# Four graph layers on one core: gathers that wait per block, row sums moved off GpSimd, a longer list with its own shares, and five changes of order

## The chip, the cores and the metric
One Trainium2 chip, one core. The time is the device time of one launch in microseconds, lower is better; the median of several runs is compared.

## The reference
Four residual layers over one graph of 2708 nodes with 128 features; each ends in a layer norm of x plus the layer's output. adj is 2708 x 2708, sparse (about eight weighted neighbours per row beside the diagonal, weights 0.05 to 1).

```python
# layer 0: attention with one score per column, over signed adj
hw = x @ W; e = leaky_relu((pos @ hw) @ a1 + (neg @ hw) @ a2)   # pos = adj > 0
out0 = (softmax(where(adj > 0, e, -9e15), axis=1) * adj) @ hw
# layer 1: relu(Dinv (adj + I) Dinv (x W1^T + b1)), D = row sums of adj + I
# layer 2: attention with e - 1e9 * (1 - adj): the largest weight of a row wins
# layer 3:
s = x @ msg_w[:, :D].T; d = x @ msg_w[:, D:].T
messages = gelu(s[:, None] + d[None] + msg_b)
agg = einsum('ijd,ij->id', messages, adj)
h = gelu(concat([x, agg]) @ upd_w.T + upd_b) + x
out3 = layernorm(h) * ln_w + ln_b
```

## The kernel before
Rows are cut into 22 blocks of 128 (the last has 20), columns of adj^T into six chunks of 512 (CH = 6). adj^T is read three times as 22 blocks of 1.354 MB into a ring of eight slots (`ring`), by SyncE's DMA queue; adj itself is read once as 22 blocks into two slots (`rows`), four of them by SyncE, the rest by GpSimd's queue.

**First pass (e).** ScalarE takes the Sign of each ring block as bf16 (`binT`); TensorE multiplies it by `u3`, three bf16 parts of hw @ a and a column of ones, with `u3` as the weights (4 columns) and 512 columns moving. The result, 4 x 2708, is copied out and turned by 22 small matmuls against `sel` into a score per row (`zd`, `ee`). GpSimd adds every ring block into `S` (L927), whose column sums are later the row sums of adj; a slot is loaded again when both Sign (`c_sg`) and sum (`o_S`) are done. A short chain between VectorE, TensorE and ScalarE gives the weights `wts` and their bf16 parts `w3`.

**Layer-0 pass.** From block 21 down: `share0` (fp32, six chunks into six PSUM banks) and `weight_sums` from the Sign again. The last seven blocks (TAIL) go chunk by chunk, with the epilogue (transposes, norm, projection by W1, scaling by `dinv`) behind each chunk in a software pipeline of ten steps (SLOTS). Blocks 0 to 7 lie in the ring already and are multiplied for layer 1 while the epilogue runs (`shares1_until`).

**Extraction.** VectorE meanwhile finds in each block of adj rows the eight largest of each of eight segments, then the eight largest of all (`T8`, `TOP` = 8) and their places; GpSimd turns places into node numbers (`IX`, `look`). Neighbours beyond the eighth go to `edges`. `EARLY` and `AHEAD` say how many blocks are extracted ahead of the scores and ahead of layer 0's epilogue.

**Layer-1 pass.** The remaining ring blocks, then `tail1` chunk by chunk with an epilogue that ends in `near2f`. ScalarE applies Relu to each block to count negatives (`c_neg`).

**Layer 2.** One gather per block from `near2f` (`G2`), norm by groups (GROUPS2), transposes, and pd3 = x3 @ wd, stored as `near3`.

**Layer 3.** Blocks go in pairs (NG3 = 11). Per pair GpSimd issues CAP gathers of listed neighbours (`Go`) and TOP per block (`G3`), each 128 rows of 512 bytes. The list: rows with more than TOP neighbours put them into CAP x 128 entries per pair, by matmuls of 0/1 matrices `M` (`rows_to_list`, `lists`, `take_list`), and come back by `A` (`list_to_rows`). VectorE adds own shares (`before_gelu`), ScalarE applies Gelu, VectorE weights and sums (`aggregate`), TensorE transposes into PSUM, ScalarE copies, TensorE multiplies (`new_features`), ScalarE applies Gelu (`features`), VectorE norms twice (`update`). Every gather waits for its predecessor:

```python
k = next(gathers)
if k:
    pool.wait_ge(o_g, k)
pool.indirect_dma_start(..., engine_sem=o_g).then_inc(signal, 16)
```

All orders are written out by hand, engine by engine. A separate general path runs only if a check on the data asks for it; with these inputs it doesn't run, and the largest pair has 476 neighbours beyond the seventh.

## Time and profile before

| | us |
|---|---|
| median of 3 runs | 833.01 (827.39 to 834.03) |
| the profiled execution | 838.18 |
| its span, first to last instruction | 836.4 |

| engine | busy us | share |
|---|---|---|
| TensorE matmul | 519.4 | 62% |
| TensorE weight load | 309.0 | 37% |
| VectorE | 537.3 | 64% |
| ScalarE | 303.2 | 36% |
| GpSimd | 516.5 | 62% |

The busy shares are means over stages of different kinds. A wait in brackets behind a row is the idle time of that engine just before it and what ended it. Times in the timeline are from the start of the span.

### The profile page before, as it was taken

The numbers are of one execution on the slowest core, as the hardware profiler recorded it, in microseconds if no ns is written. First come the engines' busy times: TensorE is split into PE (matmuls) and PEld (weight loads), VectorE is DVE, ScalarE is ACT, GpSimd is POOL, SyncE is SP. The second block draws the span as 40 slices with busy tenths as digits, with TensorE's granted clock in tenths as the row PEclk, the third lists the DMA queues.
The fourth block names the chain that finished last, engine by engine and source line by source line (L and its number), as shares of the span: only waits on it lengthen the run. The fifth ranks groups of instructions, "written<-read, shape, count | busy, mean of one in ns | idle before, by whom it ended". The sixth has DMA issues, their size and how long they took to land.

```text
span 836.4 us, 6607 instructions
## 1 busy us (share of the span) xinstructions
PE 519.4 (62%) x1860; PEld 309.0 (37%) x1860; DVE 537.3 (64%) x1513; ACT 303.2 (36%) x357; POOL 516.5 (62%) x513
## 2 busy tenths in 40 slices
PE   1216475699969999979898455552355424554152
PEld 1202114244437465444345344442344313443131
DVE  3095964707999653999524473649876696767753
ACT  0229571345951332196745112012322222231321
POOL 6997729997687330686500460777777767776760
PEclk9969655599996999999989555855666566655655
DMA  8967760169995310389801121112111222122210
GB/s 349 409 215 303 293 278 2 66 230 421 382 352 177 99 68 1 133 344 395 344 1 38 54 67 42 51 49 54 52 50 50 55 51 55 50 53 54 50 30 6
DMA packets 35034, 120.71 MB, mean 144 GB/s; under 512 B 9014, under 2 KB 21748, under 8 KB 25972
## 3 DMA queue, kind: packets, MB, share of 16 engines
q1 hardware_dynamic: 20258, 80.99, 24.9%
q0 software_dynamic: 9888, 38.44, 14.6%
q10 hardware_dynamic: 4846, 0.80, 0.6%
q8 instruction: 16, 0.26, 0.1%
q14 instruction: 26, 0.21, 0.1%
HBM read 114.66 MB, written 5.55 MB: 144 GB/s over the span
## 4 chain that ended last, share of the span: by engine, by line
PE 34%; DMA 33%; DVE 13%; issue 10%; ACT 4%; ACTq 3%; POOL 2%; POOLq 0%; SPq 0%
PE ps L115 32%; DMA G<-near,IX 19%; DMA ring<-in_adjT_dram 10%; DMA Go<-near,IO 3%; POOL X L927 2%; ACTq L982 2%; ACTq L985 1%; DVE agg L1797 1%; DVE w L1568 1%; DVE w L1570 1%; DVE u L1492 1%; DVE u L1494 1%; DVE u L1490 1%; DVE G L1794 1%; PE ps L1252 1%
## 5 line engine op out<-in xcount | busy, mean ns | idle before, releaser
L917 POOL DMA_INDIRECT G<-near,IX x176 | 179.1, 1018 | 64.0 <-DMA G<-near,IX 54.4
L927 POOL TENSOR_TENSOR X<-X,ring 128x2708 f32<-128x2708 f32 (+1 forms) x22 | 129.8, 5901 | 29.7 <-DMA ring<-in_adjT_dram 27.0
L115 PE MATMUL ps<-ring,xT_s 128*128 128x512 f32 (+2 forms) x264 | 115.3, 580 | 9.1 <-DMA ring<-in_adjT_dram 9.1
L115 PE MATMUL ps<-ring,hwu 128*128 128x512 f32 (+3 forms) x264 | 119.3, 607 | 1.0 <-ACT hwu L1019 1.0
L115 PE MATMUL ps<-ident,agg 128*128 128x128 f32 (+1 forms) x44 | 16.8, 482 | 161.2 <-DVE agg L1797 161.2
L1502 DVE FIND_INDEX8 I<-V,rows 128x8 uint32<-128x340 f32 (+2 forms) x176 | 88.1, 503 | 0.0
L1512 DVE MAX8 V<-rows 128x8 f32<-128x340 f32 (+2 forms) x176 | 85.5, 496 | 0.8
L115 PEld LDWEIGHTS ps<-ring,hwu 128*128 128x128 f32 (+1 forms) x264 | 52.9, 210 | 67.3 <-issue 66.0
L115 PEld LDWEIGHTS ps<-ident,agg 128*128 128x128 f32 (+1 forms) x44 | 10.6, 299 | 168.7 <-DVE agg L1797 168.7
L1026 ACT ACTIVATE binT<-ring 128x2708 bf16<-128x2708 f32 (+1 forms) x22 | 54.0, 2455 | 43.8 <-PE ps L115 36.1
L1788 DVE TENSOR_TENSOR G<-G,ps 128x1024 f32<-128x1024 f32 (+1 forms) x22 | 26.8, 1216 | 67.0 <-DMA G<-near,IX 67.0
L115 PEld LDWEIGHTS ps<-ring,xT_s 128*128 128x128 f32 (+1 forms) x264 | 47.4, 200 | 58.3 <-issue 45.0
L115 PE MATMUL ps<-binT,u 128*4 128x512 bf16 (+1 forms) x132 | 40.3, 460 | 43.6 <-ACT binT L1006 25.4
L1006 ACT ACTIVATE binT<-ring 128x2708 bf16<-128x2708 f32 (+1 forms) x22 | 52.7, 2450 | 29.5 <-PE ps L115 15.6
L917 POOL DMA_INDIRECT G<-near2f,WIX x22 | 22.2, 1007 | 63.9 <-DMA near2f<-hwu 57.5
L1091 ACT ACTIVATE binT<-ring 128x2708 bf16<-128x2708 f32 (+1 forms) x22 | 53.9, 2450 | 11.7 <-DMA ring<-in_adjT_dram 11.7
L917 POOL DMA_INDIRECT Go<-near,IO x33 | 31.7, 962 | 38.9 <-DMA near<-pd 24.3
L936 POOL DMA_DIRECT2D rows<-in_adj_dram x18 | 11.2, 622 | 69.3 <-DVE I L1502 69.1
L949 POOL TENSOR_TENSOR look<-look 128x256 f32<-128x256 f32 (+6 forms) x110 | 43.2, 393 | 8.6
L1797 DVE TENSOR_REDUCE agg<-G 128x128 f32<-128x1152 f32 (+1 forms) x22 | 45.9, 2086 | 0.8
L1131 ACT ACTIVATE G<-G 128x1152 f32<-128x1152 f32 (+1 forms) x22 | 25.6, 1162 | 35.4 <-DVE G L1788 35.4
L115 PEld LDWEIGHTS ps<-binT,u 128*4 128x4 bf16 (+1 forms) x132 | 11.4, 99 | 71.9 <-ACT binT L1006 34.3
(239 smaller groups left out, 1024.8 us busy)
## 6 DMA issues: line engine op xcount, KB each, us to landing
ring<-in_adjT_dram SPq DMA_DIRECT2D x48, 1354.0 KB, 12.5
rows<-in_adj_dram POOLq DMA_DIRECT2D x17, 1354.0 KB, 8.7
rows<-in_adj_dram SPq DMA_DIRECT2D x4, 1354.0 KB, 10.5
G<-near,IX POOLq DMA_INDIRECT x176, 2.5
xT_s<-in_xT_dram SPq DMA_DIRECT2D x1, 1354.0 KB, 6.1
near<-hwu SPq DMA_DIRECT2D x1, 1344.0 KB
out_dram<-yo SPq DMA_DIRECT2D x21, 64.0 KB, 1.7
near2f<-hwu SPq DMA_DIRECT2D x5, 256.0 KB
```

The costliest lines, as they stand in the source:

```text
L115: return pe.matmul(dst, lhsT, rhs, start=start, stop=stop, skip_group_check=True)
L917: pool.indirect_dma_start(out=dst, out_offset=None, in_=table, in_offset=bass.IndirectOffsetOnAxis(ap=index, axis=0), engine_sem=o_g).then ...
L927: pool.tensor_tensor(S[0:rn(j), 0:N], S[0:rn(j), 0:N], ring[0:rn(j), j % RING, :], ALU.add).then_inc(o_S, 1)
L949: lk.done(pool.tensor_tensor(look[0:r, :, 0:width], look[0:r, :, 0:width], look[0:r, :, width:2 * width], ALU.add))
L1006: act.activation(binT[0:rn(j), j % 2, :], ring[0:rn(j), j % RING, :], ACT.Sign).then_inc(c_sg, 1)
L1026: act.activation(binT[0:rn(j), p % 2, :], ring[0:rn(j), j % RING, :], ACT.Sign).then_inc(c_sg, 1)
L1091: act.activation(binT[0:rn(j), j % 2, :], ring[0:rn(j), j % RING, :], ACT.Relu, scale=-1.0, accum_out=negs[0:rn(j), j:j + 1]).then_inc(c_n ...
L1131: act.activation(at, at, ACT.Gelu).then_inc(c_msg, 1)
L1502: return dve.max_index(I64[0:rn(n), n % 2, 8 * s:8 * s + 8], V64[0:rn(n), n % 2, 8 * s:8 * s + 8], segment(n, s))
L1512: dve.max(V64[0:rn(n), n % 2, 8 * s:8 * s + 8], segment(n, s)).then_inc(v_max, 1)
L1788: dve.tensor_tensor(G3[0:r, q, 0:TOP, :], G3[0:r, q, 0:TOP, :], own.unsqueeze(1).broadcast_to([r, TOP, D]), ALU.add).then_inc(v_pre, 1)
L1797: dve.tensor_reduce(agg[0:r, n % 2, :], at.rearrange("p k d -> p d k"), AX.X, ALU.add).then_inc(v_agg, 1)
```

## The change
- **Waits per block of gathers.** `all_begun` waits once ahead of each block's (or list's) gathers for all before it; inside a block gathers follow without a wait. Gathers of a block n in layer 3 wait for the aggregate of block n - 3, those of a list for the listed sum of the pair before.
- **First pass without GpSimd's sums.** `S`, its 22 additions and its 22 matmuls are gone. Row sums come from VectorE, one reduction of the 64 largest values per block, in two halves (blocks 0 to 14, then 15 to 21: `row_sums`, `row_scales`, and `scaled_late` on ScalarE). The Sign block becomes the weights (128 columns) and `u3` the four moving columns: 22 matmuls per block instead of six, straight into one column group per row block; copies and `sel` matmuls go.
- **List products with own shares.** `E2` holds edges and own shares side by side; `lists` brings the own shares of listed rows along (321 columns instead of 193), VectorE copies them to `ownL` and adds them to `Go` itself (`listed_before_gelu`), and TensorE's part of that goes. Own shares now hold both the message part and x @ u1 plus bias, in one bank for three pairs in turn, so `new_features` has two matmuls left.
- **Seven slots and four lists.** TOP 8 to 7, CAP 3 to 4; 18 gathers per pair instead of 19.
- **Order.** The small weights load from GpSimd's queue instead of ScalarE's; the diagonal is loaded after the Signs; near0 is stored at block 14; x is loaded at the end of the first pass; deviations come ahead of copies on ScalarE in the epilogues of layers 1 and 2; list 1 is built after layer 2; five blocks are extracted ahead of the scores and 15 ahead of layer 0's end; seven ring blocks instead of eight are multiplied ahead; the last two updates come at the end.

```diff
-AHEAD = 13
-TOP = 8
-CAP = 3
+FIRST = 5
+AHEAD = 15
+LATE = 14
+TOP = 7
+CAP = 4
+LISTED = EDGE + 128
+EW = LISTED + 128
+MSLOTS = 10
+LEAD3 = 3
...
                 if j >= RING:
                     sp.wait_ge(c_sg, j - RING + 1)
-                    sp.wait_ge(o_S, j - RING + 2)
                 load_ring(j)
...
-            half = NB - RING
-            pool.memset(found[:, :], 0.0).then_inc(o_S, 1)
-            for k in range(NB):
-                j = k if k < half else NB - 1 - (k - half)
-                pool.wait_ge(s_ring[j % RING], in_first(j))
-                pool.wait_ge(o_S, k + 1)
-                pool.tensor_tensor(S[0:rn(j), 0:N], S[0:rn(j), 0:N], ring[0:rn(j), j % RING, :], ALU.add).then_inc(o_S, 1)
...
+            def all_begun(so_far):
+
+                if so_far:
+                    pool.wait_ge(o_g, so_far)
...
                 pool.wait_ge(v_list, g + 1)
-                if g >= 2:
-                    pool.wait_ge(p_opre, g - 1)
+                if g:
+                    pool.wait_ge(v_opre, g)
+                all_begun(NB + (2 * TOP + CAP) * g)
                 for k in range(CAP):
                     gather(Go[:, g % 2, k, :], near3[:, :], IO[:, g, k:k + 1], s_go[g % 2])
                 for n in (2 * g, 2 * g + 1):
-                    if n >= QUEUE3:
-                        pool.wait_ge(v_agg, n - QUEUE3 + 1)
+                    if n < LEAD3:
+                        pool.wait_ge(c_d, len(GROUPS2))
+                    else:
+                        pool.wait_ge(v_agg, n - LEAD3 + 1)
+                    all_begun(NB + (2 * TOP + CAP) * g + CAP + TOP * (n % 2))
...
             for j in range(NB):
                 pe.wait_ge(c_sg, j + 1)
-                for c, (at, m) in enumerate(chunks):
-                    last = mm(pe, ps[0:4, at:at + m], u3[0:rn(j), j, :], binT[0:rn(j), j % 2, at:at + m], j == 0, j == NB - 1)
+                for i in range(NB):
+                    last = mm(pe, bank(0, 4 * i, 4)[0:rn(i), :], binT[0:rn(j), j % 2, i * P:i * P + rn(i)], u3[0:rn(j), j, :], False, j == NB - 1)
...
-                for j in range(min(4 * k + 4, RING)):
+                for j in range(min(4 * k + 4, RING - 1)):
...
+            def scaled_late():
+
+                act.wait_ge(v_rs, 3)
+                act.activation(dinv[:, 0, AHEAD:NB], dinv[:, 0, AHEAD:NB], ACT.Sqrt, bias=ones[:, 0:1]).then_inc(c_dinv, 1)
+                act.wait_ge(v_rs, 4)
+                act.wait_ge(c_hw1, CH)
+                for n in range(AHEAD, NB):
+                    last = act.activation(hw1[0:rn(n), n, :], hw1[0:rn(n), n, :], ACT.Copy, scale=dinv[0:rn(n), 1, n:n + 1])
+                last.then_inc(c_hw1, 1)
...
+                w = LISTED if g else EDGE
                 for k in range(CAP):
                     for i in range(2):
                         n = 2 * g + i
-                        last = mm(pe, list_bank[:, k, 0:EDGE], M[0:rn(n), n, k * P:(k + 1) * P], edges[0:rn(n), n, :], i == 0, i == 1)
+                        last = mm(pe, list_bank[:, k, 0:w], M[0:rn(n), n % MSLOTS, k * P:(k + 1) * P], E2[0:rn(n), n, 0:w], i == 0, i == 1)
...
+            def listed_before_gelu(g):
+                dve.wait_ge(s_go[g % 2], 16 * CAP * (g // 2 + 1))
+                if g >= 2:
+                    dve.wait_ge(p_sums, g - 1)
+                if g:
+                    own = ownL[:, g % 2, :, :]
+                else:
+                    dve.wait_ge(p_opre, 1)
+                    own = bank(3, 0, CAP * D).rearrange("p (k d) -> p k d", d=D)
+                dve.tensor_tensor(msgo[:, g % 2, :, :], Go[:, g % 2, :, :], own, ALU.add).then_inc(v_opre, 1)
...
+            rows_to_list(1)
             rows_to_list(2)
             list_to_rows(0)
+            take_list(1)
             for g in range(NG3):
+                listed_before_gelu(g)
                 before_gelu(2 * g)
                 if g + 3 < NG3:
                     rows_to_list(g + 3)
                 aggregate(2 * g)
-                if g:
+                if 0 < g < NG3 - 1:
                     update(g - 1)
...
+            update(NG3 - 2)
+            dve.wait_ge(v_out, NG3 - 1)
             update(NG3 - 1)
```

## Rows read from the trace of the kernel before

**Rows 1.** The page's costliest groups: GpSimd's sums (columns as the page explains).

```profile
L927 POOL TENSOR_TENSOR X<-X,ring 128x2708 f32<-128x2708 f32 (+1 forms) x22 | 129.8, 5901 | 29.7 <-DMA ring<-in_adjT_dram 27.0
```

**Rows 2.** Busy time by stretch, end of the first pass (from:to, us, engines, clock, DMA).

```profile
core 0: us, PE busy (x) PEld busy (x) DVE busy (x) ACT busy (x) POOL busy (x), PEclk, DMA share, GB/s
98.00:119.00 21.00, 13.08 (x33) 3.35 (x34) 19.79 (x70) 14.76 (x6) 2.62 (x1) 0.50 0.99 409
```

**Rows 3.** VectorE's timeline, first pass (start us, us, instruction).

```profile
48.03 5.77 DVE L1492 CAST u<-uf 128x22 bf16<-128x22 f32 x1
...
109.22 0.17 DVE L1526 CAST posf<-pos 128x8 f32<-128x8 uint32 x1
...
117.83 0.17 DVE L1526 CAST posf<-pos 128x8 f32<-128x8 uint32 x1
...
140.01 4.47 DVE L1561 TENSOR_SCALAR gm<-ident,gm 2x2 f32<-2x2 f32 x1
```

**Rows 4.** TensorE's and ScalarE's timelines, from the first pass to layer 0's epilogue.

```profile
119.37 4.81 ACT L1006 ACTIVATE binT<-ring 128x2708 bf16<-128x2708 f32 x2 [1.41 <-DMA ring<-in_adjT_dram]
...
127.19 9.27 PE L115 MATMUL ps<-sel,xT_s 4*128 4x2 f32 x44 [0.55 <-ACT xT_s L1010]
...
145.70 0.98 ACT L1019 ACTIVATE hwu<-hwu,wts 20x128 f32<-20x128 f32 x3
...
171.75 4.81 PE L115 MATMUL ps<-ring,hwu 128*128 128x512 f32 x12
...
249.45 1.03 PE L115 MATMUL ps<-binT,w 128*32 128x512 bf16 x6 [6.16 <-ACT binT L1026]
...
258.62 6.50 PE L115 MATMUL ps<-ones,X 128*128 128x1 f32 x44
...
273.88 0.31 ACT L1075 ACTIVATE dinv<-dinv,ones 128x22 f32<-128x22 f32 x1 [20.67 <-DVE dinv L1577]
...
278.24 0.60 PE L1246 MATMUL ps<-ident,accT 128*128 128x128 f32 x4
```

**Rows 5.** TensorE's weight loads by form (busy us, mean ns, idle before).

```profile
L115 PEld LDWEIGHTS ps<-sel,xT_s 4*128 4x128 f32 x42 | 9.0, 327 | 1.2 <-ACT xT_s L1010 1.2
```

**Rows 6.** Layer-1 pass: SyncE's queue and TensorE's timeline.

```profile
361.12 38.20 SPq L814 DMA_DIRECT2D ring<-in_adjT_dram  x14
...
416.01 12.23 PE L115 MATMUL ps<-ring,xT_s 128*128 128x512 f32 x16 [2.85 <-DMA ring<-in_adjT_dram]
```

**Rows 7.** Layer 2 and the first gather of layer 3, timeline of all engines.

```profile
497.46 0.18 DVE L1674 RECIPROCAL rstd<-std 128x4 f32<-128x4 f32 x1 [2.86 <-ACT std L1119]
...
500.00 0.60 ACT L1122 ACTIVATE x3T<-ps 128x512 f32<-128x512 f32 x1 [2.57 <-PE ps L1369]
...
503.57 0.18 DVE L1674 RECIPROCAL rstd<-std 128x4 f32<-128x4 f32 x1 [2.86 <-ACT std L1119]
...
522.20 0.97 POOL L917 DMA_INDIRECT Go<-near,IO  x1 [24.25 <-DMA near<-pd]
```

**Rows 8.** GpSimd: all gathers of layer 3 (ns min/median/max), and a direct DMA with its successor.

```profile
L917 POOL DMA_INDIRECT G<-near,IX x176: 882/944/2027, 526.0 to 810.8; - x176
...
189.90 0.62 POOL L936 DMA_DIRECT2D rows<-in_adj_dram  x1
190.54 1.06 POOL L943 TENSOR_TENSOR look<-places,posf 128x512 f32<-128x512 f32 x1
```

**Rows 9.** VectorE over one pair of blocks in layer 3: its stretch, and its timeline.

```profile
642.02:669.20 27.18, 19.72 (x39) 0.62 0.21 52
...
642.02 1.22 DVE L1788 TENSOR_TENSOR G<-G,ps 128x1024 f32<-128x1024 f32 x1 [6.19 <-DMA G<-near,IX]
...
648.85 0.41 DVE L1734 TENSOR_TENSOR t<-hh,X 128x256 f32<-128x256 f32 x1
...
654.04 0.28 DVE L1786 TENSOR_TENSOR G<-pd,ps 128x128 f32<-128x128 f32 x1
...
660.08 0.75 DVE L1692 COPY listed<-ps 128x579 f32<-128x579 f32 x1
```

**Rows 10.** TensorE behind the last aggregate, timeline.

```profile
819.48 0.61 PE L115 MATMUL ps<-ident,agg 20*128 20x20 f32 x2 [10.41 <-DVE agg L1797]
```

More of the change, by code:

```diff
@@ L1 @@
-import itertools
 from contextlib import ExitStack
@@ L1104, in _ @@
             for s in range(SLOTS):
+                if 0 <= s - 2 < CH:
+                    deviations(CH, s - 2)
+                    normal(CH, s - 2)
                 if 0 <= s - 3 < CH:
@@ L1148, in features, with deviations3 @@
                     act.wait_ge(v_h, g)
-                act.activation(hh[:, :, :], bank(3, 0, 2 * D).rearrange("p (b d) -> p b d", d=D), ACT.Gelu).then_inc(c_h, 1)
-            def deviations3(g):
-                for k in range(2):
+                act.activation(hh[:, :, :], bank(g % 3).rearrange("p (b w) -> p b w", w=2 * D)[:, :, D:2 * D], ACT.Gelu).then_inc(c_h, 1)
+            def deviations3(g, first=0, last=2):
+                for k in range(first, last):
                     act.wait_ge(v_mv, 2 * CH + len(GROUPS2) + 2 * g + k + 1)
@@ L1196, in _ @@
                     mm(pe, bank(7, 8, 1), ones[:, :], wa_sum[:, :], True, True).then_inc(p_w2a, 1)
-            pe.wait_ge(c_eT, CH // 2)
-            pe.wait_ge(v_eT, CH // 2)
-            for n in range(NB):
-                last = mm(pe, bank(6, 2 * n, 2)[0:rn(n), :], xT_s[0:4, own_columns(n)], sel[:, :], True, True)
-            last.then_inc(p_ecol, 1)
-            pe.wait_ge(k_set, 17)
+            pe.wait_ge(k_set, 16)
             pe.wait_ge(v_e, 1)
@@ L1288, in _ @@
                     pe.wait_ge(c_zs, 3)
-                    pe.wait_ge(o_S, NB + 1)
-                    for n in range(NB):
-                        last = mm(pe, bank(6, n, 1)[0:rn(n), :], S[:, own_columns(n)], ones[:, 0:1], True, True)
-                    last.then_inc(p_sum, 1)
                     for b in range(4):
@@ L1308, in _ @@
             shares1_until(CH - 1)
-            for j in range(RING, MAIN1):
+            for j in range(RING - 1, MAIN1):
                 pe.wait_ge(s_ring[j % RING], in_layer1(j))
+                if j == AHEAD:
+                    pe.wait_ge(c_hw1, CH + 1)
                 for c in range(CH):
@@ L1363, in _ @@
                     lists(0)
-                    lists(1)
                 pe.wait_ge(v_x3, g + 1)
@@ L1440, in _ @@
             own_shares(1)
+            own_shares_listed()
+            lists(1)
             for g in range(NG3):
-                listed_before_gelu(g)
                 if g + 2 < NG3:
@@ L1464, in _ @@
             dve.memset(edges[:, :, :], 0.0)
-            dve.memset(T9[:, :, :], 0.0)
+            dve.memset(T8[:, :, :], 0.0)
+            dve.memset(diag[:, :], 0.0)
             dve.memset(IX[:, NB - 1, :], 0)
@@ L1471, in _ @@
             dve.memset(hwu[:, NB - 1, :], 0.0)
+            dve.memset(X[:, NB - 1, :], 0.0)
             dve.memset(negs[:, :], 0.0)
@@ L1522, in extract_rest @@
                                          accum_out=cnt[0:r, n:n + 1])
+                dve.tensor_reduce(dinv[0:r, 0, n:n + 1], V, AX.X, ALU.add)
                 few.done(dve.max_index(places8, T8[0:r, n, :], V))
+                few.done(dve.memset(T8[0:r, n, TOP:8], -1.0))
                 dve.match_replace(edges[0:r, n, SEGS * 8:2 * SEGS * 8], T8[0:r, n, :], V, 0.0)
                 dve.tensor_tensor(edges[0:r, n, 0:SEGS * 8], I64[0:r, n % 2, :], offs[0:r, :], ALU.add)
-                dve.tensor_copy(posf[0:r, n, :], places8).then_inc(v_pos, 1)
+                dve.tensor_copy(posf[0:r, n, :], places8[:, 0:TOP]).then_inc(v_pos, 1)
             def extract(first, last):
@@ L1643, in _ @@
             dve.wait_ge(o_ix, NB)
+            few.done(dve.tensor_copy(T8[:, :, TOP], diag[:, :]))
             few.done(dve.tensor_copy(wf[:, 0, :], IX[:, :, 0]))
@@ L1649, in _ @@
             dve.tensor_copy(WIX[:, :], wf[:, 0, :]).then_inc(v_win, 1)
+            dve.wait_ge(c_neg, NB)
+            dve.wait_ge(p_l1, MAIN1)
+            dve.tensor_copy(E2[:, :, 0:2 * SEGS * 8], edges[:, :, :])
+            few.done(dve.tensor_copy(E2[:, :, EDGE - 1], lrow[:, :]))
             for c in range(CH):
@@ L1659, in _ @@
             few.done(dve.tensor_tensor(more[:, 1, :, :], more[:, 1, :, :], badv[:, 3, :].unsqueeze(2).broadcast_to([P, NB, SEGS * 8]), ALU.add))
-            few.done(dve.tensor_tensor(edges[:, :, 2 * SEGS * 8:3 * SEGS * 8], more[:, 1, :, :], more[:, 0, :, :], ALU.mult))
+            few.done(dve.tensor_tensor(E2[:, :, 2 * SEGS * 8:3 * SEGS * 8], more[:, 1, :, :], more[:, 0, :, :], ALU.mult))
             def normal2(g, first, count):
@@ L1708, in _ @@
             rows_to_list(0)
-            rows_to_list(1)
             take_list(0)
```

234 lines of the change are left out of this document (113 added, 121 removed).

## Prediction
> **What bounds the kernel now.** I read the slices of the page first, then the costliest groups, then the engines' own timelines stage by stage. No engine is busy above 64% of the span, so each stage has its own limit. In the first pass over adj^T, GpSimd adds all 22 blocks into S at 5.9 us each, 129.8 us in all [rows 1]; a ring slot is reloaded only after that sum, while the DMA engines could deliver 409 GB/s [rows 2]. The sums also hold VectorE up: a cast of 22 elements takes 5.77 us [rows 3], the length of one sum, while 128x22 instructions of the same kind elsewhere take about 0.2. The last ring block lands at 119.4, but the steady part of the layer-0 pass begins only at 171.75 [rows 4]. From there to 278 TensorE sets the pace, with a DMA stall of 6.16 us, 6.50 us for S's 44 small matmuls and a wait of ScalarE of 20.67 us for the row sums [rows 4]. In the layer-1 pass the reloads set it: the first is issued at 361.1, the last six blocks' matmuls start at 416.0 when the last load lands [rows 6]. Layer 2 goes by a cycle of 6.1 us per group [rows 7]. Layer 3 (522.2 to the end) goes by GpSimd: one pair of blocks takes 27.18 us, VectorE is busy for 19.72 of it and waits 6.19 for a gather [rows 9].
>
> **First pass and the way to layer 0.** Without the sums the pass goes by DMA. Until its last block lands it needs 22 ring blocks, xT, seven blocks of adj rows (five extracted ahead, two beyond) and near0: 31 x 1.354 MB = 42 MB; at 409 GB/s [rows 2] 102.6 us, with some 3 us of start 105.5, 14 us earlier than now. From there: two Sign instructions 4.9 [rows 4]; the last block's 22 small matmuls about 3; the reads of zd 1.7; then 3.1 to the scaled hwu (now 145.70 [rows 4], of which one 2x2 instruction spent 4.47 [rows 3] behind a sum); 9.4 for the first layer-0 block at the low clock, 1 for its weight sums, 6 for the second block. That is 29 us in place of 52.4 (119.4 to 171.75), since the transposing matmuls (9.27 us [rows 4]) and the stalled casts are gone. The third block starts at 134.6, **37 us earlier**.
> The price of the new matmuls (128 columns of weights, 4 moving columns, bf16, 22 per block instead of 6) is in no row. Nearest are single passes of fp32: 9.27/44 = 0.21 us with two moving columns at the low clock, 6.50/44 = 0.15 with one at a higher [rows 4]; the weight load alone shows 327 ns [rows 5]. Below, no row keeps them from almost nothing. I take 0.13, 2.9 us per block, under the 3.3 us at which blocks land; at 0.21 (4.6) the pass ends about 10 us later, at 0.33 it is a rival below.
> The Trainium skill (TensorE: Matmul & The Clock Gate, LDWEIGHTS) puts a weight load at the number of its columns over 1.2 ns, so 107 ns for 128 whatever the rows; the sum by it would be 2.3 us per block and the same forecast. The row of 327 ns for four rows of weights, which is one fp32 pass at the low clock, lies far above it; no row here has a bf16 load this wide.
> The 20 small weight loads move from ScalarE's queue (until 33.9 us) to GpSimd's, where a direct DMA takes 0.62 [rows 8]: some 13 us beside nothing else; TensorE needs them at block 8, about 43 us. ScalarE can copy hwu from about 10 us; the diagonal's DMAs come behind its Signs and are needed only for the row sums. The S memset goes too. Cost nothing, and if the small loads landed later than 43 us, each us delays the pass until the eight ring slots absorb it.
>
> **Layer 0.** TensorE needs 72.5 us from its third block to its last seven (250.4 - 171.75 less the stall). Loads wanted in that time: 14 ring blocks and 9 of adj rows, 23 x 3.3 = 76 us of 79, so I leave 2 us of the 6.2 us stall. The S sums' 6.50 us [rows 4] go, and about 2 us of low clock that followed their wait. Row sums now come from VectorE: one reduction of 64 elements per block, 0.2 on top of 8.6 per block (109.22 to 117.83 [rows 3]). It resumes at 119.5 and must do ten blocks before the square root: 119.5 + 88 + 3 = 211; ScalarE copies the first sums at some 215, and TensorE wants them at 226. Hidden by 11 us. So the first transpose of layer 0's sums, now 278.2, comes 37 + 4 + 6.5 + 2 = **50 us** earlier (42 to 54).
>
> **Layer 1.** One block fewer (seven) is multiplied ahead of the first reload: 5 x 0.87 us of TensorE on the path, 4.5. The reload phase is 14 ring blocks and three of rows in 55 us [rows 6]; five blocks of rows are left after 17, most of them loaded earlier, so 14.5 loads, 48.5: 6.5 less. The late scaling stands in ScalarE ahead of its Sign of block 14, and TensorE waits for it ahead of block 15: extraction ends at some 327, scaling at 334 to 338, TensorE gets there at 344. Behind it on ScalarE are eight Relus whose count frees no further slot. The new copy of edges (2816 elements, 3 us) waits for the last Relu, about 359, and lies under the tail's 12.23 us [rows 6]. If that cover went, both would cost some 5 us. **11 us**. ScalarE's order in the epilogue (deviations ahead of copies) gives 3: the last one now waits 3.5 us behind copies.
>
> **Layer 2.** A deviation waits in ScalarE behind the previous group's pd copy: 497.46 to 503.57 is the period, 2.86 of it that wait [rows 7]. Issued behind the x3T copy (500.00 [rows 7]) the cycle is 3.9. Six cycles give about 12; list 0 with four parts instead of three costs 2.6 more ahead of the first group (matmuls 5.6 for 4.2), and list 1's 2.65 leaves the chain. **10 us** (6 to 12).
>
> **Layer 3.** Start: own parts become 256 columns wide, about 12 us of TensorE instead of 8; then come own shares, lists(1), rows_to_list(1) and (2) and take_list(1), all ahead of the first sum: VectorE begins the first pair 23 us after the first gather, where L1788 starts now after 15. GpSimd: a gather has a median near 0.94, and 0.30 idle before it, for its predecessor's signal; 19 make 27 us with the stretched ones [rows 8, 9]. Without that wait nothing stands between a DMA and the next instruction (189.90 + 0.62, next at 190.54 [rows 8]): 18 x 1.02 + three waits of 0.6 = 20.2 us per pair. VectorE: its own work is 27.18 - 6.19 = 21.0. Added: the listed sum 128x512 0.68; the copy of own shares out of PSUM 0.67 (0.75 for 579 elements [rows 9]); take_list 0.53, rows_to_list 0.6 (four instructions a third longer), list_to_rows 0.35. Removed, an eighth to a ninth of the wide ones: 1.04. So **22.7 per pair: VectorE becomes the bound**. GpSimd's new waits allow it: batch g starts when the listed sum of g-1 is done, and its last gather lands 21 us later, due at 36. Eleven pairs are 250 us, less what the ends lack (three rows_to_list, two updates at 5.2 (648.85 to 654.04 [rows 9]), one list_to_rows, two take_list: 28), plus the checks' 3.7 now uncovered and 2 of gathers in the last pairs: 228. After the last aggregate, now at 819.5 with 17 us to the end [rows 10], 16 are left: 2.7 less of matmuls, but an update between. 23 + 228 + 16 = 267, at best 260; I take 264 against 314.2 (836.4 - 522.2): **50 us** (35 to 58).
>
> **Sum.** 50 + 11 + 3 + 10 + 50 = 124; span 712, with 1.8 around it 714. The profiled run, 838.18, lies 0.6% above the median 833.01: forecast **711 us**.
>
> **Rivals.** (a) The gap or the stretching of gathers stays: today's average of a gather is 27.18/19 = 1.43. Then 18 take 25.7, GpSimd stays the bound, +40: 751. For it: gathers reach 2.0 us beside VectorE [rows 8], and VectorE will now be busy all the time; against it: most are 0.94. The Trainium skill (SBUF — State Buffer, the "DVE blocks DMA" trap) says that a two-port VectorE instruction locks GpSimd out of writing descriptors; that is a rule against denser gathers, and would give (a)'s time. The casts of 5.77 us show the same lock the other way round. (b) The new matmuls cost 0.33 each [rows 5]: 7.2 us per block, the pass ends at 178, +66: 777; half of that at 0.24. For it the row; against it 0.21 measured for a pass with its load. (c) The other side: the waits for the listed sum and for three blocks make gathers and VectorE alternate. It decides if a batch can't begin until the pair before has been aggregated; then a pair costs 22.7 + 18 + 2.5 = 43 and eleven add some 225: 936, slower. Against it: the waits read one pair earlier. (d) All hidden things stay hidden and TensorE's clock stays up: 690.
>
> **Chances.** Forecast (695 to 735) 0.62, (a) 0.15, (b) or a milder form 0.11, (d) 0.09, (c) 0.03. The range 688 to 757 takes in the forecast's own bounds and (a), and leaves most of (b) and (c) out. A change under 1% can't be told from none here: faster 0.95, same 0.02, slower 0.03.
>
> **What would show it.** The layer-0 pass steady at about 135; the first transpose at 228; reloads at 306 and their end at 354; first layer-2 gather at 403, first layer-3 gather at 448; a pair of blocks in 22 to 23 us with VectorE hardly idle and gathers under 1.1 us. I am wrong if TensorE runs without a pause in the first pass, if GpSimd has no idle time in layer 3, or if VectorE's extraction is still awaited at the square root.

## Result: faster by 9.4%, less than the forecast 14.6%

| | before | changed |
|---|---|---|
| median, us (ten runs of each; range) | 831.82 (827.39 to 834.03) | 753.8 (749.03 to 757.99) |
| span of the profiled execution | 836.4 | 750.0 |
| busy: TensorE, VectorE, GpSimd | 519.4, 537.3, 516.5 | 465.7, 505.4, 371.2 |

The ratio is 0.906, with a 95% interval of 0.904 to 0.908. The forecast was 711 us with a range of 688 to 757. So the direction held, but the change gave 78 us where 122 were forecast, and the time lies in the range only because the range took in rival (a), at 751 us: GpSimd stayed the bound of layer 3.

**Where the 86.4 us between the two spans came from.** Each stage is measured between the same events in both traces.

| stage, up to | forecast | measured |
|---|---|---|
| third block of layer 0 | 37 | 32.1 (171.75 to 139.68) |
| first transpose of layer 0's sums (added) | 13 | 9.9 (278.24 to 236.25, so 42.0 in all) |
| start of layer 1's tail | 11 | 15.5 |
| first gather of layer 2 | 3 | 3.5 |
| first gather of layer 3 | 10 | 13.2 |
| end | 50 | 12.1 |

Layer 3 missed by 38 us. Layer 0 came 8 us short and layers 1 and 2 gave 8 us more than forecast. These misses cancel by luck, so that layer 3 began at 447.9 us where 448 had been forecast.

**The first pass after.** These are stretches of it (from:to, us, engines with counts, clock, DMA); they answer to [rows 2].

```profile
core 0: us, PE busy (x) PEld busy (x) DVE busy (x) ACT busy (x) POOL busy (x), PEclk, DMA share, GB/s
2.70:27.00 24.30, 11.55 (x91) 10.58 (x91) 10.95 (x48) 9.49 (x11) 12.00 (x28) 0.86 0.99 342
27.00:65.00 38.00, 8.55 (x202) 7.56 (x202) 11.09 (x50) 22.31 (x10) 5.67 (x10) 0.50 1.01 424
65.00:118.00 53.00, 9.09 (x242) 8.01 (x242) 27.57 (x114) 26.77 (x11) 24.36 (x43) 0.50 1.00 372
```

The DMA share is full from start to end, so the pass is bound by transfers, as forecast. Their mean rate is lower than the 409 GB/s taken. The timelines of ScalarE and TensorE around it, and on to layer 0's epilogue and layer 1's tail, answer to [rows 4, 6]; the row of busy time is the stretch of layer 1's reloads:

```profile
44.60 0.83 PE L121 MATMUL ps<-u,binT 128*128 128x4 bf16 x22 [5.74 <-ACT binT L1001]
...
112.16 2.46 ACT L1001 ACTIVATE binT<-ring 128x2708 bf16<-128x2708 f32 x1 [2.06 <-DMA ring<-in_adjT_dram]
...
139.68 4.81 PE L121 MATMUL ps<-ring,hwu 128*128 128x512 f32 x12
...
217.18 1.03 PE L121 MATMUL ps<-binT,w 128*32 128x512 bf16 x6 [6.08 <-ACT binT L1021]
...
220.94 0.31 ACT L1081 ACTIVATE dinv<-dinv,ones 128x15 f32<-128x15 f32 x1
...
236.25 0.60 PE L1257 MATMUL ps<-ident,accT 128*128 128x128 f32 x4
...
343.24 2.15 ACT L1071 ACTIVATE xT_s<-xT_s,dinv 128x128 f32<-128x128 f32 x7 [0.27 <-DVE dinv L1584]
...
358.50 12.26 PE L121 MATMUL ps<-ring,xT_s 128*128 128x512 f32 x28
...
308.00:360.00 52.00, 51.48 (x157) 26.16 (x156) 34.02 (x138) 50.26 (x49) 23.79 (x43) 1.00 0.94 373
```

The 22 new matmuls of a block take 0.83 us together. The last full ring block is seen to land at 112.2 instead of 119.4. The square root has no wait for VectorE left in front of it (20.67 us before), but TensorE still waits 6.08 us for a load ahead of the last seven blocks. That wait is not steady: number 12 below is the same kernel once more and has 3.85 us there, and six other runs that leave layer 0 alone have 3.83 to 7.71. The late scaling has 2.15 us on ScalarE and delays nobody. Layer 1's reload phase is no longer bound by DMA: from 308 to 360 us TensorE is busy for 51.48 of 52 us.

**Layer 2 after**, the timeline of VectorE and the first gather of layer 3; these answer to [rows 7]:

```profile
426.93 0.18 DVE L1693 RECIPROCAL rstd<-std 128x4 f32<-128x4 f32 x1 [0.36 <-ACT std L1128]
430.55 0.18 DVE L1693 RECIPROCAL rstd<-std 128x4 f32<-128x4 f32 x1 [0.36 <-ACT std L1128]
...
447.94 0.97 POOL L919 DMA_INDIRECT Go<-near,IO  x1 [7.93 <-DMA near<-pd]
```

The wait of 2.86 us for the deviation is 0.36 now, and the period is 3.62 us, where 3.9 was forecast.

**Layer 3 after.** First come two pairs of blocks, then VectorE's step that waits for the gathers, then some of GpSimd's gathers; they answer to [rows 8, 9].

```profile
590.50:615.91 25.41, 12.13 (x43) 8.23 (x42) 20.99 (x42) 6.67 (x9) 18.50 (x19) 0.73 0.20 53
615.91:641.30 25.39, 10.32 (x28) 6.74 (x27) 21.08 (x42) 6.67 (x9) 18.48 (x19) 0.60 0.20 52
...
615.91 1.09 DVE L1818 TENSOR_TENSOR G<-G,ps 128x896 f32<-128x896 f32 x1 [3.42 <-DMA G<-near,IX]
```

```profile
589.67 0.94 POOL L919 DMA_INDIRECT G<-near,IX  x1 [0.77 <-DMA G<-near,IX]
590.92 0.94 POOL L919 DMA_INDIRECT G<-near,IX  x1 [0.30 <-issue]
592.16 0.94 POOL L919 DMA_INDIRECT G<-near,IX  x1 [0.30 <-issue]
...
594.66 1.43 POOL L919 DMA_INDIRECT G<-near,IX  x1 [0.30 <-issue]
...
603.12 0.94 POOL L919 DMA_INDIRECT Go<-near,IO  x1 [0.30 <-issue]
604.83 1.99 POOL L919 DMA_INDIRECT G<-near,IX  x1 [0.77 <-DMA Go<-near,IO]
```

Inside a block the gathers wait for nothing, and the 0.30 us ahead of each is still there. The releaser in the brackets is now "issue" instead of the predecessor. At each of the three borders of a pair, where a wait for VectorE and one for the earlier gathers stand together, it is 0.77 to 0.80. The whole pair adds up: 18.5 busy + 15 x 0.30 + 3 x 0.78 = 25.3 us. VectorE waits 3.42 of 25.39, so its own work is 22.0; 22.7 had been forecast.

### The profile page after: what moved, and what is told of

It reads as the page before. It is cut to its first block, busy times and chain, and to the rows that moved or that the text cites. A ratio compares the mean times of both kernels' runs of the same rounds, so it can differ in the third digit from the quotient of the medians.

```text
span 750.0 us, 6873 instructions
## 1 busy us (share of the span) xinstructions
PE 465.7 (62%) x1987; PEld 273.9 (37%) x1987; DVE 505.4 (67%) x1592; ACT 301.8 (40%) x362; POOL 371.2 (49%) x499
## 4 chain that ended last, share of the span: by engine, by line
PE 38%; POOL 22%; DMA 18%; issue 11%; DVE 4%; ACT 3%; SPq 1%; ACTq 0%; POOLq 0%
PE ps L121 37%; POOL G L919 19%; DMA ring<-in_adjT_dram 12%; POOL Go L919 4%; DMA G<-near,IX 3%; DMA Go<-near,IO 1%; ACT binT L1001 1%; DMA G<-near2f,WIX 1%; DMA xT_s<-in_xT_dram 1%; PE ps L1257 1%; PE ps L1263 1%; DVE I L1503 1%; DVE V L1513 0%; SPq L822 0%; ACTq L1004 0%
## 5 line engine op out<-in xcount | busy, mean ns | idle before, releaser
L919 POOL DMA_INDIRECT G<-near,IX x154 | 158.1, 1026 | 58.3 <-issue 41.2
L121 PE MATMUL ps<-ring,xT_s 128*128 128x512 f32 (+2 forms) x264 | 109.8, 560 | 0.5 <-DMA ring<-in_adjT_dram 0.5
L121 PE MATMUL ps<-E,M 128*128 128x321 f32 (+2 forms) x192 | 70.1, 529 | 17.3 <-DVE IO L1719 10.4
L121 PE MATMUL ps<-u,binT 128*128 128x4 bf16 (+1 forms) x484 | 18.2, 167 | 79.7 <-ACT binT L1001 79.7
L121 PEld LDWEIGHTS ps<-E,M 128*128 128x128 f32 x192 | 43.9, 246 | 41.2 <-issue 35.0
L919 POOL DMA_INDIRECT Go<-near,IO x44 | 41.9, 951 | 26.3 <-issue 10.1
L949 POOL TENSOR_TENSOR look<-places,posf 128x448 f32<-128x448 f32 (+1 forms) x22 | 20.5, 933 | 56.1 <-DVE posf L1529 56.1
L1818 DVE TENSOR_TENSOR G<-G,ps 128x896 f32<-128x896 f32 (+1 forms) x22 | 23.8, 1080 | 36.0 <-DMA G<-near,IX 36.0
L1146 ACT ACTIVATE G<-G 128x1024 f32<-128x1024 f32 (+1 forms) x22 | 23.2, 1057 | 58.5 <-DVE G L1818 58.5
L121 PEld LDWEIGHTS ps<-u,binT 128*128 128x128 bf16 (+1 forms) x484 | 16.0, 104 | 81.9 <-ACT binT L1001 78.8
```

Of the source, the lines that this page charges most:

```text
L121: return pe.matmul(dst, lhsT, rhs, start=start, stop=stop, skip_group_check=True)
L919: pool.indirect_dma_start(out=dst, out_offset=None, in_=table, in_offset=bass.IndirectOffsetOnAxis(ap=index, axis=0), engine_sem=o_g).then ...
L949: lk.done(pool.tensor_tensor(look[0:r, :, :], places[0:r, :].unsqueeze(1).broadcast_to([r, TOP, SEGS * 8]), posf[0:r, n, :].unsqueeze(2).b ...
L1146: act.activation(at, at, ACT.Gelu).then_inc(c_msg, 1)
L1818: dve.tensor_tensor(G3[0:r, q, 0:TOP, :], G3[0:r, q, 0:TOP, :], own.unsqueeze(1).broadcast_to([r, TOP, D]), ALU.add).then_inc(v_pre, 1)
```

## Experiments

Ratios are against the kernel before, run beside them. That kernel's own median moved between 832 and 837 us from one set of runs to the next, so differences below 1% are read from the traces. Numbers 5 to 12 ran on one chip, and there the changed kernel has the ratio 0.901 (number 12). Traces scatter too: in eight runs with the same first pass the third block of layer 0 starts between 139.22 and 141.03 us. Where an experiment starts from "no waits", that is the second one below.

**1. Every gather waits for its predecessor again.**

```diff
             def gather(dst, table, index, signal):
+                if seen[0]:
+                    pool.wait_ge(o_g, seen[0])
+                seen[0] += 1
```

> The changed kernel, but each gather waits again for its predecessor's signal, as in the kernel before. Theory now (the 0.30 us ahead of each gather belongs to the indirect DMA's issue, the wait costs nothing): nothing changes, 748 to 757 us, gathers in layer 3 keep 0.30 idle ahead of them. The prediction's theory (the idle time is the wait): 18 gathers x 0.30 x 11 pairs = some 59 us slower in layer 3, over 800 us.

Measured: 756.24 us, ratio 0.910 (0.906 to 0.914), against 0.906 for the changed kernel; a pair of blocks takes 25.50 us. Two gathers of its trace:

```profile
540.80 0.94 POOL L923 DMA_INDIRECT G<-near,IX  x1 [0.30 <-DMA G<-near,IX]
...
553.42 0.94 POOL L923 DMA_INDIRECT Go<-near,IO  x1 [0.71 <-DMA Go<-near,IO]
```

Nearly all gathers look like the first; a few inside a block, like the second, show 0.71 to 0.80. From the first to the last gather layer 3 takes 279.0 us, against 275.7 and 277.2 in two traces of the changed kernel. So the 165 waits that this edit adds to layer 3 cost 2 to 3 us together, where the prediction's theory has 59. The wait on which the prediction spent its largest term was not the cost.

**2. No waits among gathers at all.**

```diff
             def all_begun(so_far):
-                if so_far:
-                    pool.wait_ge(o_g, so_far)
+                pass
```

> The changed kernel without any wait of a gather for earlier gathers, so the first gather of each block or list has one wait where it now has two. Theory now: a second wait costs about 0.47 us on GpSimd (0.77 idle at a block's start against 0.30 inside it), three per pair of blocks, so 0.47 x 3 x 11 = 15 us less in layer 3 and 1 to 3 us less in layer 2: 735 to 738 us. Rival (the 0.77 is the wait for data or a fixed cost of changing the target): 750 to 757. The prediction's theory (a gather without a wait follows at once) gives the same as the changed kernel or a little less.

Measured: 736.35 us, ratio 0.886 (0.882 to 0.891), 17 us below the changed kernel. One pair (its stretch), the gathers across a border from block to list, and one further on:

```profile
544.72:568.70 23.98, 10.13 (x34) 6.79 (x34) 20.78 (x44) 6.67 (x10) 18.49 (x18) 0.71 0.20 55
```

```profile
539.82 0.94 POOL L918 DMA_INDIRECT G<-near,IX  x1 [0.30 <-issue]
541.07 0.94 POOL L918 DMA_INDIRECT Go<-near,IO  x1 [0.30 <-issue]
...
547.57 1.48 POOL L918 DMA_INDIRECT G<-near,IX  x1 [0.30 <-issue]
```

The idle time at a border falls from 0.77 to 0.30, and all gathers of layers 2 and 3 but the first of each have 0.30 to 0.31 ahead of them. The waits for VectorE's aggregate or listed sum are still there. So it is the wait for the earlier gathers that adds 0.47 where it stands behind a wait for VectorE; alone, as in number 1, it is over within the 0.30 and nearly free. It is not the number of waits: the first gather of a list (541.07) still has two here, both for VectorE (`v_list` and `v_opre`), and 0.30 ahead of it. Three borders per pair and eleven pairs make 15.5 of the 17 us; layer 2 gives 1.5 between its first gather and layer 3's.

The row of 1.48 shows what is left above 0.94: it starts within one of VectorE's two wide products of a pair (L1823, 547.01 to 548.23 us). The Trainium skill (SBUF — State Buffer, SBUF: two separate sides) says that a VectorE instruction with two SBUF inputs and a GpSimd one that reads SBUF exclude each other for the whole instruction. The trace agrees: in this run, the kernel before and the changed one, each gather of layer 3 that begins 0.03 us or more into a wide product ends 0.8 to 0.9 us behind the product, and so takes up to 2.0 us; all others of the pair shown take 0.94 to 1.14. Together this costs some 1.5 us per pair, about what the prediction's 1.02 per gather had allowed for, and not the 5.5 that rival (a) put down to the gap and the stretching together.

**3. No waits, and five gathers per block.** It leaves out each row's sixth and seventh neighbours.

```diff
-                    for k in range(TOP):
+                    for k in range(TOP - 2):
                         gather(G3[0:rn(n), n % QUEUE3, k, :], ...)
```

> As the kernel without waits among gathers, and with five gathers per block in layer 3 instead of seven: it leaves out the messages of each row's sixth and seventh neighbours (their slots stay zero, VectorE's work is as wide as before). GpSimd needs 14 x 1.40 = 19.6 us per pair, less the second waits. If VectorE's own work is 22.0 to 22.7 us per pair, as predicted, it becomes the bound: 25.4 - 22.3 = 3.1 us per pair below the changed kernel, 34 in all, some 715 to 722 us, with VectorE without a wait for gathers. Rival (VectorE's work is stretched by the gathers beside it, and shrinks with them): the pair takes 20 to 21 us, 695 to 705 us. Rival (each sees the other's signals late, so that both wait): over 725.

Measured: 712.5 us, ratio 0.856 (0.852 to 0.859). One pair, and GpSimd's only wait above 0.31 us in it:

```profile
546.15:567.95 21.80, 10.90 (x34) 7.29 (x34) 20.80 (x45) 6.66 (x10) 14.10 (x14) 0.73 0.19 49
```

```profile
556.71 0.94 POOL L918 DMA_INDIRECT Go<-near,IO  x1 [3.74 <-DVE msgo L1809]
```

Now GpSimd waits for VectorE. A pair takes 21.80 us, and layer 3 takes 265.4 (446.24 to 711.6) where the prediction had 264 for a VectorE-bound layer. The rival in which VectorE's work shrinks with the gathers falls: its busy time is 20.80 with 14 gathers beside it and 20.78 with 18. The prediction's price of VectorE was right within 1 us per pair, and its price of GpSimd wrong.

**4. Gathers may run six blocks ahead of the aggregate.**

```diff
-LEAD3 = 3
+LEAD3 = 6
```

> The changed kernel, but gathers of a block n in layer 3 may begin when block n - 6 is aggregated, instead of n - 3. Theory now (GpSimd never waits for an aggregate but at the start): same time, 748 to 757 us. Rival (c) of the prediction in a mild form (the waits for aggregates delay the gathers): the pair of blocks shorter than 25.4 us and the time below 745.

Measured: 751.59 us, ratio 0.902 (0.898 to 0.906); the pair takes 25.52 us. Gathers are not held back by aggregates, so rival (c), which needed that, has nothing to rest on even in a mild form.

**5. No waits, and no signal at a gather's issue.**

```diff
-    in_offset=bass.IndirectOffsetOnAxis(ap=index, axis=0), engine_sem=o_g).then_inc(signal, 16)
+    in_offset=bass.IndirectOffsetOnAxis(ap=index, axis=0)).then_inc(signal, 16)
```

> The kernel without waits among gathers, and the gathers no longer post a signal of the engine when they are issued (nothing waits for it any more). Theory A (the 0.30 us ahead of each gather is that post, an instruction of its own that the profile doesn't show): gathers follow at 0.95 us, GpSimd needs 18 x 0.95 + stretching, below VectorE's 21.85 per pair, so VectorE becomes the bound: (24.04 - 21.9) x 11 = 23 us less and 2 to 4 less in layer 2, 708 to 714 us. Theory B (the 0.30 belongs to the indirect DMA itself): 734 to 739 us, with 0.30 still ahead of each.

Measured: 736.86 us, ratio 0.885 (0.881 to 0.889), as without the edit.

```profile
549.30 0.94 POOL L918 DMA_INDIRECT G<-near,IX  x1 [0.31 <-issue]
550.55 0.94 POOL L918 DMA_INDIRECT G<-near,IX  x1 [0.30 <-issue]
```

The 0.30 is neither the wait nor the engine's signal at issue; the signal at landing is still there. It goes with the indirect DMA, and what it consists of stays open.

**6. The kernel before without GpSimd's sums.** It leaves out the row sums of adj. The waits for them ahead of layer 0's reloads and of the 44 small matmuls go too.

```diff
                 if j >= RING:
                     sp.wait_ge(c_sg, j - RING + 1)
-                    sp.wait_ge(o_S, j - RING + 2)
...
-                pool.tensor_tensor(S[0:rn(j), 0:N], S[0:rn(j), 0:N], ring[0:rn(j), j % RING, :], ALU.add).then_inc(o_S, 1)
```

> The kernel before, with one part taken out: GpSimd's 22 sums of ring blocks and the slot's wait for them. It leaves out the row sums of adj (S stays as it was set, the 44 small matmuls against it remain), so layer 1's scaling is another. Theory now: the pass is then bound by DMA as in the changed kernel, the last Sign ends at some 117 instead of 124 us, VectorE's casts and the 2x2 instruction lose their stalls of 4 to 6 us, and the 9.3 us of transposing matmuls stay; the third block of layer 0 starts at 150 to 157 (171.75 before, 139.7 in the changed kernel), and the time is 806 to 818 us. Rival (all of the 32 us come from the sums, the new form of the matmuls gives nothing): third block at 140, 800 us. Rival (TensorE, with six matmuls of 512 columns per block at the low clock, was next): third block after 165, over 825 us.

Measured: 812.37 us, ratio 0.971 (0.967 to 0.975). The cast of [rows 3], the last Signs and the third block of layer 0:

```profile
43.41 0.19 DVE L1484 CAST u<-uf 128x22 bf16<-128x22 f32 x1
...
111.23 4.81 ACT L998 ACTIVATE binT<-ring 128x2708 bf16<-128x2708 f32 x2 [1.99 <-DMA ring<-in_adjT_dram]
...
150.32 4.81 PE L115 MATMUL ps<-ring,hwu 128*128 128x512 f32 x12
```

A cast that took 5.77 us beside a sum takes 0.19. The third block lies at the early end of the expected 150 to 157. The sums thus account for 21.4 of the 32.1 us at the third block: 8.1 at the last landing (119.37 to 111.23) and 13.3 of the way from there (52.4 to 39.1). The other 10.7 come with the rest of the change. They are near the 9.27 us of transposing matmuls [rows 4] that it drops, but no run separates those.

**7. The changed kernel without the store of near0**, which only the general path reads. ScalarE's wait for the store goes with it; nothing waited there in the changed kernel's trace.

```diff
-                if j == NB - 8:
-                    sp.wait_ge(c_hw, 8)
-                    sp.dma_start(bass.AP(near0.tensor, ...), hwu[:, 0:NB - 1, 0:D]).then_inc(s_near, 16)
-                    sp.dma_start(near0[P * (NB - 1):N, :], ...).then_inc(s_near, 16)
```

> The changed kernel without the store of near0, which only the general path reads. 1.387 MB less in a pass that is bound by DMA (about 400 GB/s): 3.4 us earlier at the third block of layer 0, and none of it lost behind it: 747 to 752 us, 3.4 us below the changed kernel. Rival (its writes lie beside the reads and cost nothing): no change, 752 to 756 us.

Measured: 750.54 us, ratio 0.898 (0.894 to 0.901). The last full Sign of the first pass, and the third block:

```profile
108.56 2.46 ACT L997 ACTIVATE binT<-ring 128x2708 bf16<-128x2708 f32 x1 [2.61 <-DMA ring<-in_adjT_dram]
...
135.45 4.81 PE L121 MATMUL ps<-ring,hwu 128*128 128x512 f32 x12
```

The Sign is 3.6 us earlier (112.16 in the changed kernel) and the third block 4.2 (139.68), where 3.4 were expected. So a write in a saturated stretch costs its full transfer time: 1.387 MB in 3.6 to 4.2 us are 330 to 385 GB/s, near the 393 GB/s at which the changed kernel's pass goes from 2.7 to 112.2 us.

**8. The small loads back on ScalarE's queue.**

```diff
-                pool.dma_start(dst, src).then_inc(s_w2, 16)
...
+                act.dma_start(dst, src).then_inc(s_w2, 16)
```

> The changed kernel with its 20 small loads of weights back on ScalarE's queue, ahead of the Signs. The prediction put the move at nothing. Theory now: ScalarE issues them until some 20 to 25 us, the first slot is free again only after that, while eight slots and three blocks of rows are all loaded at about 35 us, so that the DMA engines hardly pause: 0 to 3 us slower, 753 to 757 us. Rival (the Signs lag behind the loads and the engines run dry): the third block of layer 0 later by 5 to 10 us, 759 to 764 us.

Measured: 760.35 us, ratio 0.909 (0.905 to 0.913), against 0.901 for the changed kernel on the same chip. ScalarE's queue at the start, its first function, and the pass's last stretch and what it delays:

```profile
20.41 12.07 ACTq L986 DMA_DIRECT2D a_s<-in_a_dram  x8
32.51 1.28 ACT L993 ACT_TABLE_LOAD   x1 [32.51 <-issue]
```

```profile
65.00:118.00 53.00, 8.47 (x225) 7.38 (x222) 35.04 (x143) 23.95 (x11) 24.61 (x43) 0.50 0.93 351
...
144.81 4.81 PE L121 MATMUL ps<-ring,hwu 128*128 128x512 f32 x12
```

The third block comes 5.1 us later, and the theory (0 to 3 us) falls. ScalarE begins at 32.5 instead of 10.3 us, its Signs and so the free slots come late, and the DMA share from 65 to 118 is 0.93, where the changed kernel has 1.00. The prediction had put this move at nothing. It is worth 5 us at the third block, and some 7 in the whole time by the two ratios: in a pass bound by transfers a pause of the queue is lost.

**9. The product W2 a behind block 2 instead of block 8.**

```diff
-                if j == 8:
+                if j == 2:
```

> The changed kernel with the product W2 a on TensorE behind block 2 of the first pass instead of block 8; VectorE waits for it ahead of its sixth block of extraction (idle from 29 to 56 us), and SyncE's queue waits for VectorE ahead of a load of adj rows. Theory now: the DMA engines are busy in that time anyway, so the first pass doesn't get shorter; one or two more blocks of rows are loaded within it (up to 3.3 us each later) and as many fewer later, where TensorE waits 6.1 us for loads: 750 to 757 us, with third block of layer 0 later by 0 to 6 us and the wait before the tail shorter by as much. Rival (the held queue costs transfers): 743 to 749 us, with the last Sign earlier.

Measured: 753.29 us, ratio 0.899 (0.895 to 0.903).

```profile
140.86 4.81 PE L121 MATMUL ps<-ring,hwu 128*128 128x512 f32 x12
...
220.08 1.03 PE L121 MATMUL ps<-binT,w 128*32 128x512 bf16 x6 [7.96 <-ACT binT L1021]
```

Nothing gained. VectorE's pause is gone (it waits 4.0 us for the product where it waited 26.0), but as many blocks of rows as before, seven, are loaded ahead of the scores: not more than five are extracted there, paused or not. So the edit took no load away from layer 0, and the theory's exchange never took place. The third block is 1.2 us later. The wait before the tail is 7.96, just above the 3.83 to 7.71 of the runs that leave layer 0 alone, so its growth shows nothing.

**10. No waits, and x loaded after the first pass.**

```diff
+            sp.wait_ge(c_sg, NB)
             sp.dma_start(X[:, 0:NB - 1, :], ...).then_inc(s_xl, 16)
```

> The kernel without waits among gathers, and SyncE's queue issues the load of x (1.387 MB, needed only in layer 0's norm) after the last Sign of the first pass instead of right behind the last ring loads; the DMA engines, busy to the end of the pass, move only 126 GB/s from 118 to 140 us. Theory: x takes 3.4 to 4.6 us of the pass's transfers, so the third block of layer 0 starts at 136 to 137 us (140.3 without the edit), the wait before the tail stays, and the time is 3 to 4 us lower, 732 to 734 us. Rival (x stands behind the ring loads in its queue and costs them nothing): third block at 140, same time as without it.

Measured: 737.69 us, ratio 0.884 (0.880 to 0.888). The stretch behind the last landing, and the third block:

```profile
110.00:118.00 8.00, 2.19 (x64) 2.00 (x65) 0.00 (x0) 5.39 (x3) 0.00 (x0) 0.50 0.27 18
...
139.59 4.81 PE L121 MATMUL ps<-ring,hwu 128*128 128x512 f32 x12
```

The theory falls. The third block moves by 0.7 us only (140.27 without the edit), which is within the scatter of equal passes, and the last full Sign not at all (112.60 and 112.17). Without the edit x's transfer filled 110 to 118 us (share 0.89, 175 GB/s), behind the ring blocks in the same queue, and cost them nothing that can be seen. In number 7 the store stood ahead of ring loads, and cost 4.2.

**11. No waits, and blocks 15 and 16 of adj rows loaded after layer 0's last Sign.**

```diff
                 elif n + ROWS < NB:
                     pool.wait_ge(v_row, n + 1)
+                    if n + ROWS == AHEAD:
+                        pool.wait_ge(c_sg, 2 * NB)
```

> The kernel without waits among gathers, and GpSimd's queue issues the loads of blocks 15 and 16 of adj rows only after the last Sign of layer 0 (now at 207.0 and 215.9 us, where SyncE's last ring reloads are still landing; their extraction starts only after 229 us). Theory (the 5.5 us that TensorE waits ahead of layer 0's last seven blocks are transfers, and one of them is block 15's 1.354 MB): the wait shrinks by 3.3 us and the time to 731 to 735 us, with layer 1's late scaling still hidden. Rival (the reloads are slow for their slots, not for the other queue): wait as before, 735 to 739 us.

Measured: 735.06 us, ratio 0.880 (0.877 to 0.884), 18.4 us below the changed kernel beside it (number 12, ratio 0.901, 753.41 us). Nearly all of that is the missing waits: against the other runs without them (736.35 to 737.69, ratios 0.884 to 0.886) 1 to 3 us are left, and the intervals overlap.

```profile
214.24 0.60 PE L121 MATMUL ps<-binT,w 128*32 128x512 bf16 x6 [1.92 <-ACT binT L1022]
...
231.09 0.60 PE L1258 MATMUL ps<-ident,accT 128*128 128x128 f32 x4
...
439.87 7.44 PE L121 MATMUL ps<-w3c,x3T 128*20 128x128 f32 x20 [0.33 <-ACT x3T L1136]
...
442.34 0.97 POOL L918 DMA_INDIRECT Go<-near,IO  x1 [10.80 <-DMA near<-pd]
...
467.43 0.94 POOL L918 DMA_INDIRECT Go<-near,IO  x1 [2.73 <-DVE msgo L1811]
```

TensorE's wait before the tail is 1.92 us instead of 5.49, and the first transpose of layer 0's sums comes at 231.09, where the eight runs that leave layer 0 alone have 233.9 to 237.6. So the other queue's loads were the cause of a good part of the wait, as the theory said, though with its scatter the size is not sharp. Of the two, block 15's must be the one, since block 16's was issued only at 215.9. But little reaches the end. The first transpose is 5.9 us earlier than without the edit (236.95), layer 2's first gather 5.3, layer 3's first 3.7, and the last gather 0.9 (706.58 and 707.51). Part of it went at the start of layer 3. These are the stretch from 436 to 448 us in the kernel without the edit, and the same in this one:

```profile
436.00:448.00 12.00, 8.86 (x48) 6.84 (x49) 7.11 (x28) 5.71 (x13) 2.22 (x3) 1.00 0.27 83
```

```profile
436.00:448.00 12.00, 11.20 (x37) 8.74 (x37) 3.97 (x9) 3.01 (x7) 4.44 (x5) 0.58 0.23 69
```

The granted clock is 0.58 where it was 1.00, so TensorE's own parts take long, VectorE starts late and GpSimd waits 2.73 us for it. That clock is no mark of the edit: from 436 to 442 us the two traces of the changed kernel, number 12 being the second, have 0.85 and 0.50, so equal kernels differ there too.

**12. The changed kernel once more**, as the reference of number 11.

> The changed kernel itself, once more, on the chip of the kernel above, as its reference: 748 to 757 us, with the pair of blocks at 25.4 us in layer 3.

Measured: 753.41 us, ratio 0.901 (0.897 to 0.906); a pair takes 25.5 us.

## Why the prediction was right, and where it was wrong

**The failed step** is the price of GpSimd in layer 3: "Without that wait nothing stands between a DMA and the next instruction", hence 20.2 us per pair. The row behind it was a direct DMA followed by a TENSOR_TENSOR [rows 8]. Between indirect DMAs 0.30 us stand whether there is a wait (experiment 1), none (2), or neither wait nor engine's signal (5). The pair's 20.2 was short by 15 x 0.30 = 4.5 for the gap, and by 0.5 because a border costs 0.78 where 0.6 was taken; that gives 25.2, and 25.4 was measured. At 22.7 VectorE could not become the bound, and layer 3 gained 12.1 us instead of 50.

**That the time lay in the range** is owed to rival (a), and its 751 us is in part luck. It had half of the mechanism: the gap stayed, but the stretching is no more than the prediction had allowed for. Its number also needs the rest of the sum to hold, and that held only because layer 0's miss and those of layers 1 and 2 cancel. At 0.15 the rival had too small a chance, because the brackets of the kernel before named the predecessor's signal as the releaser of those 0.30 us. That name says which event came last ahead of the start, and not that the time would go with it.

**VectorE's work** (22.7 forecast, 22.0 measured) was nearly right. Experiment 3, where it is the bound, shows 21.80 per pair and 265.4 us of layer 3; the prediction's sum gives 267, of which it took 264. With the other bound, eleven gathers fewer at 1.24 us are 13.6: from the first to the last gather layer 3 takes 275.7 us instead of 288.6, and what follows takes 0.8 us more.

**The first pass** was bound by transfers as forecast, and the sums were most of its gain (experiment 6). Mis-sized was its rate: 409 GB/s had been read from one late stretch [rows 2]. The first 24 us reach only 342, with small loads and their short rows in them, and the mean from 2.7 to 112.2 us is 393, which makes 43.0 MB where 42 were counted. The last full block landed by 112.2 instead of 105.5; the way from there to the third block took 27.5 us, 29 forecast.

**The new matmuls** cost 0.83 us per block at a granted clock of 0.50, 0.038 each, far below the 0.13 taken and outside the bounds from the fp32 rows (0.15 to 0.33), though not below "almost nothing". Rival (b) fell with it. Its 0.33 was a misreading: 327 ns is how long one load lasts, but by the same row 42 of them kept the engine busy for 9.0 us, 0.21 each, since they overlap [rows 5]. The Trainium skill (TensorE: Matmul & The Clock Gate, LDWEIGHTS) gives a load of 128 columns 107 ns, and the profile of the changed kernel agrees, with a mean of 104 ns for each of these loads:

```profile
L121 PEld LDWEIGHTS ps<-u,binT 128*128 128x128 bf16 (+1 forms) x484 | 16.0, 104 | 81.9 <-ACT binT L1001 78.8
```

But 484 of them keep the engine busy for 16.0 us only, 0.033 each. They overlap too, and a sum of single durations (2.3 us per block) would have been nearly three times too long.

**The small loads' move**, "Cost nothing", was right for where they went, and wrong for what they left: 5 us of the first pass's gain come from it (experiment 8).

**The stall before layer 0's tail** was to shrink from 6.16 to 2 us. The prediction's own terms don't give that: loads of 76 us against TensorE's 72.5 leave 3.5. It was 6.08 us in the traced run and 3.85 in number 12. These 2 to 4 us and the 5 of the first pass make up most of the 8 us that layer 0 lacks. A good part of the stall is the load of block 15, which lands beside the last reloads (experiment 11).

**Layer 0's square root, the late scaling, the copy of edges and the diagonal** are hidden, as forecast. Layer 1 gave 15.5 instead of 11 because TensorE, busy for 51.48 of 52 us, and not the reloads, bounds the phase from 308 to 360 us. The epilogue gave 3.5 for 3. Layer 2 gave 13.2 for 10: the prediction's three terms (12, less 2.6, plus 2.65) already come to 12, and the period is 3.62 us, not 3.9. From the fourth group on VectorE waits some 0.6 us for gathers, which come at 5.4 us per four, so they are next.

**Rival (c)** has nothing left: a pair takes 25.4 us and not 43, and longer leads change nothing (experiment 4). The check named in the prediction, "I am wrong if [...] GpSimd has no idle time in layer 3", is the one that fired: past the start, GpSimd waits there for nobody.

## What to carry to other kernels

A bracket names the last event ahead of an instruction, and a fixed cost of issue hides behind it. Before counting on its removal, look for an instruction of the same kind without a wait: if there is none in the trace, keep the idle time in the sum and give its removal a chance of its own. Where an engine is the bound, look at the places at which waits stand in a row and try each away: here a wait for GpSimd's own gathers behind one for VectorE cost 0.47 us, two for VectorE in a row cost nothing, and 33 such places and those of layer 2 were worth 17 us of 754. In a stretch whose DMA share is 1.0, a transfer ahead of the awaited one cost its time, and one behind it nothing that could be seen. A mean duration in a group's row is not what one instruction adds when they overlap; busy time over count is nearer. And before a difference of a few us in one stall is explained, see what two traces of the same kernel show there: here 3.85 and 6.08.

## What the runs showed of the hardware that I had not expected

- An indirect DMA of 128 rows of 512 bytes on GpSimd takes 0.94 us and 0.30 us more ahead of it, also without any wait or engine's signal. Small direct DMAs there follow each other at 0.53 us without a gap:

```profile
9.09 0.54 POOL L928 DMA_DIRECT2D w1T_s<-in_w1T_dram  x1
9.62 0.53 POOL L928 DMA_DIRECT2D w3c<-in_wdT_dram  x1
10.14 0.53 POOL L928 DMA_DIRECT2D w3c<-in_wsT_dram  x1
```

- A wait for the gathers' own signal behind one for VectorE costs 0.47 us ahead of a gather (0.77 against 0.30), though alone it is over within the 0.30. Two waits for VectorE in its place cost nothing. Why is open.
- A gather that begins within a VectorE product of two SBUF tiles ends 0.8 us behind it: 1.48 us where 0.66 of the product were left, 1.99 where nearly all of its 1.21 were.
- 22 bf16 matmuls with 128 columns of weights and four moving ones take 0.83 us with their loads, at a granted clock of 0.50.
- A GpSimd sum over 2708 columns lengthens a VectorE cast from 0.19 to 5.77 us.
